# The start of a sixteen-batch kernel on one core: order of loads, number of staging buffers, and place of the late weights

## The edit

The chunks are put in a new order: shared expert, four chunks of four batches of x each, the experts, then the six others (qkv, proj, wx, wh, base, down). Four staging buffers are used instead of two: the two new ones lie in the space of `xw`. Each half of an expert's block is stored as soon as it is cut. While the experts are staged, batch 0 of the shared expert (steps 0 to 15) and the routing run. The blocks for batch 0 are loaded as soon as all blocks are stored and the choice is known. The loads of the late chunks and of the adapters (into three buffers) are issued behind them. PE makes the product of adapter e at step 18+2e of batch 0, DVE folds it at step 19+2e, and the late chunks are cast and cut in steps 43 to 46 of batch 0 and 18 to 31 of batch 1.

```diff
+        SLOTS = [raw_w[:, 0:W], raw_w[:, W:2 * W]] + [xw[:, n].rearrange("p g t b -> p (g t b)") for n in range(2)]
...
+        SUMS = range(len(chunks), len(chunks) + 4)
+        for n in range(4):
+            chunks.append((d["xT"][4 * n:4 * n + 4].rearrange("b p c t -> p b (c t)"), None, None, None, None))
+        EXPERTS = range(len(chunks), len(chunks) + 2 * E)
         for e in range(E):
...
+        QKV = len(chunks)
...
+            return SLOTS[i % len(SLOTS)][:, 0:n]
...
+        upconv = [x[:, 0:KC * (R + 1 + D)].rearrange("p (c n) -> p c n", c=KC)
+                  for x in (oT[:].rearrange("p q t -> p (q t)"), kT[:].rearrange("p q t -> p (q t)").bitcast(F32),
+                            qT[:].rearrange("p q t -> p (q t)").bitcast(F32))]
...
+        for e in range(EF):
+            PE_AT.setdefault(18 + 2 * e, []).append(("FD", e, 0))
+            DVE_AT.setdefault(19 + 2 * e, []).append(("FO", e, 0))
+        for n, (h, it) in enumerate(((43, 0), (45, 0), (18, 1), (22, 1), (28, 1), (30, 1))):
+            ACT_AT.setdefault(h, []).append(("WH", QKV + n, it))
+            DVE_AT.setdefault(h + 1, []).append(("WL", QKV + n, it))
...
             load_chunk(0)
             load_chunk(1)
+            x_load(0)
+            for dst, src in early_consts[0:2]:
+                sp.dma_start(dst, src).then_inc(s_early, 16)
+            load_chunk(2)
+            load_chunk(3)
...
+            for i in range(len(SLOTS), QKV):
+                free(i - len(SLOTS))
                 load_chunk(i)
+                if i - len(SLOTS) in EXPERTS:
+                    store_block(i - len(SLOTS))
+            for i in range(QKV - len(SLOTS), QKV):
+                free(i)
+                store_block(i)
...
             expert_load(0, 0)
             expert_load(0, 1)
+            for i in range(QKV, QKV + 4):
+                load_chunk(i)
+            sp.dma_start(conv_bias, d["cb"].rearrange("(o e) d -> o e d", o=1)).then_inc(s_cb, 16)
+            sp.dma_start(base_bias, d["bb"]).then_inc(s_cb, 16)
+            x_load(1)
+            for e in range(EF):
+                adapter_load(e)
+            expert_load(1, 0)
+
+            transfers(True, False, False, False, 1)
+            x_load(2)
+            for i in range(QKV + 4, NCH):
+                free(i - len(SLOTS))
+                load_chunk(i)
+            expert_load(2, 0)
...
+            def fold(e):
+
+                pe.wait_ge(s_cw[e % 3], 32 * (e // 3 + 1))
+                if e >= 1:
+                    pe.wait_ge(s_cd, 2 * e)
+                w = upconv[e % 3]
+                for c in range(KC):
+                    m = mm(h_bank[0:R + 1, 0:D], w[:, c, 0:R + 1], w[:, c, R + 1:], start=(c == 0),
+                           stop=(c == KC - 1))
+                m.then_inc(s_cp, 1)
...
+            pe.wait_ge(s_pool, ALL_FILLED)
+            pe.wait_ge(s_lo, 2)
+            for h in range(2 * HC):
+                moe(h, 0)
+            routing()
             phases(pe, emit)
...
+            cast(0)
+            cast(1)
+            act.wait_ge(s_early, 16 * len(early_consts))
+            A(small[:, 256:288], small[:, 0:32], ACT.Exp, scale=-1.0).then_inc(s_ga, 1)
+            for g in range(GROUPS):
+                for i in range(4):
+                    moe(("GE", 0, g, i), 0)
+            for i in EXPERTS[0:2]:
+                cast(i)
...
+            cut(0)
+            cut(1)
+            sum_x(SUMS[0])
+            sum_x(SUMS[1])
+            moe(("HL", 0, 0), 0)
+            constants()
+            moe(("HL", 0, 1), 0)
+            sum_x(SUMS[2])
+            moe(("HL", 0, 2), 0)
+            sum_x(SUMS[3])
+            moe(("HL", 0, 3), 0)
+            gate_inputs()
+            cut(EXPERTS[0])
+            logits()
+            cut(EXPERTS[1])
+            choose(0)
+            cut(EXPERTS[2])
+            choose(1)
+            cut(EXPERTS[3])
+            gate_table()
+            for i in EXPERTS[4:]:
+                cut(i)
             phases(dve, emit)
```

More of the change, by code:

```diff
@@ L182, in mixer_kernel @@
         NCH = len(chunks)
+        hi_count = [sum(n not in SUMS for n in range(i + 1)) for i in range(NCH)]
         def stage(i):
@@ L201, in columns @@
             return ap if i not in LSTM_CHUNKS else ap.rearrange("p (c n) -> p c n", c=KC)[:, :, part]
-        s_stage = [sem("s_stage0"), sem("s_stage1")]
+        s_stage = [sem(f"s_stage{n}") for n in range(4)]
         s_hi = sem("s_hi")
@@ L214, in mixer_kernel @@
         s_idx = sem("s_idx")
-        s_cw = sem("s_cw")
+        s_cw = [sem(f"s_cw{n}") for n in range(3)]
+        s_cb = sem("s_cb")
+        s_early = sem("s_early")
+        s_fold = sem("s_fold")
         s_cp = sem("s_cp")
@@ L344, in active @@
         def active(step, on):
-            moe, cut, early, late, res = on
+            moe, cut, early, late, res, start = on
             kind = step[0]
+            if kind in ("FD", "FO", "WH", "WL"):
+                return step[2] == start
+            if start == 0 and step[0:2] in (("GE", 0), ("HL", 0), ("YE", 0)):
+                return False
             if kind in ("GE", "HL") or (kind in ("YE", "AC") and step[1] < 2):
@@ L357, in lstm_step @@
         def lstm_step(seg, on):
-            _, _, _, late, res = on
+            late, res = on[3:5]
             if seg < FIRST:
@@ L424, in load_chunk, with x_load @@
                 src = chunks[i][0]
-                sp.dma_start(as_3d(stage(i), src), src).then_inc(s_stage[i % 2], 16)
+                sp.dma_start(as_3d(stage(i), src), src).then_inc(s_stage[i % 4], 16)
+            def x_load(b):
+                wait(sp, s_xs, b)
+                sp.dma_start(xt[:], d["xT"][bass.ds(b, 1)].rearrange("o p c t -> (o p) c t")).then_inc(s_xt, 16)
             load_chunk(0)
             load_chunk(1)
+            x_load(0)
[3 more added lines that the diff above has]
+            load_chunk(3)
+            for dst, src in early_consts[2:]:
+                sp.dma_start(dst, src).then_inc(s_early, 16)
             sp.wait_ge(s_pool, ROWS_CLEAR)
@@ L431, in _ @@
                 sp.dma_start(dst, src).then_inc(s_const, 16)
[L433 to L442, removed]
@@ L444, in _ @@
-            for i in range(2, NCH):
-                sp.wait_ge(s_hi, i - 1)
-                sp.wait_ge(s_lo, i - 1)
-                load_chunk(i)
[L449 to L466, removed]
+            def free(i):
+                sp.wait_ge(s_hi, hi_count[i])
+                sp.wait_ge(s_lo, i + 1)
@@ L516, in transfers, with adapter_load @@
                     residual_store(b - 3)
+            def adapter_load(e):
+                if e >= len(upconv):
+                    sp.wait_ge(s_cd, 2 * (e - len(upconv)) + 2)
+                sp.dma_start(upconv[e % 3][:, :, 0:R + 1], d["upT"][e]).then_inc(s_cw[e % 3], 16)
+                sp.dma_start(upconv[e % 3][:, :, R + 1:], d["convT"][e]).then_inc(s_cw[e % 3], 16)
             expert_load(0, 0)
             expert_load(0, 1)
+            for i in range(QKV, QKV + 4):
[12 more added lines that the diff above has]
+            expert_load(2, 0)
             sp.wait_ge(s_cd, 2 * EF)
+            sp.wait_ge(s_lo, NCH)
             sp.dma_start(adapters.bitcast(I32), hist_flat[:, 0:EF * EB].bitcast(I32)).then_inc(s_rd, 16)
             sp.wait_ge(s_rd, 16)
[L524 to L527, removed]
+            transfers(True, True, True, False, 2)
             with sp.Fori(3, B - 1) as b:
@@ L601, in _ @@
             mm = nc.tensor.matmul
[L604 to L628, removed]
             THREE = ((0, 0), (1, 0), (0, 1))
@@ L667, in moe, with routing @@
                         ins.then_inc(s_l2, 1)
+            def routing():
+                pe.wait_ge(s_early, 16 * len(early_consts))
+                pe.wait_ge(s_set, GATE_READY)
+                for g in range(3 * KC):
+                    mm(bA[0:B, 0:E], agg[:, g, :], gw[:, g, :], start=(g == 0), stop=(g == 3 * KC - 1))
+                for c in range(KC):
+                    m = mm(bB[0:B, 0:2 * E], silu[:, c, :], tw[:, c, :], start=(c == 0), stop=(c == KC - 1))
+                m.then_inc(s_gp, 1)
+                pe.wait_ge(s_set, TABLE_READY)
+                mm(bC[:, 0:B * 8], ones16[:], table[:].rearrange("p b n -> p (b n)"), start=True, stop=True
+                   ).then_inc(s_gp, 1)
+                pe.wait_ge(s_set, SETUP_DONE)
+            def fold(e):
[3 more added lines that the diff above has]
+                w = upconv[e % 3]
+                for c in range(KC):
+                    m = mm(h_bank[0:R + 1, 0:D], w[:, c, 0:R + 1], w[:, c, R + 1:], start=(c == 0),
+                           stop=(c == KC - 1))
+                m.then_inc(s_cp, 1)
             def qk_or_v(a, tt, cols, bank, off, n, start):
@@ L689, in att @@
                         wait(pe, s_exp, 16 * a)
+                        if on[5] == 1:
+                            pe.wait_ge(s_lo, QKV + 1)
                     qk_or_v(a, tt, 0, (bA, bB)[tt], 0, 2 * D, True).then_inc(s_qkv, 1)
```

(163 more changed lines are left out.)

83 lines of the change are left out of this document (20 added, 63 removed).

## The program it belongs to

```python
x = x + attention(mixture(x, cond))    # 16 batches of 256 x 256, float32
x = x + adapter_ffn(lstm(x, cond))     # the LSTM runs over the 256 positions

def mixture(x, cond):                  # D = 256, H = 1024, 4 experts, the best 2 of each batch
    gate_in = concat(mean(x), mean(parts 0+2 of x), mean(parts 1+2 of x))
    logits = (gate_in @ gate_w + gate_b) * (1 + scale(cond)) + shift(cond)
    # softmax, top 2, weights w[batch, expert]
    return shared_expert(x) + sum_e w[:, e] * mask[e] * expert_e(x)
def adapter_ffn(x):                    # 8 adapters, one chosen for each batch
    h = relu(x @ Wd + bd);  a = h @ Wu + bu;  y = a @ Wc + bc
    return x @ base_W.T + base_b + y   # Wu, Wc and the biases can be folded into one matrix
```

## Baseline

| | |
|---|---|
| time, median of 3 runs | 1699.83 us (1696.27 to 1702.05) |
| the profiled execution: time, span | 1699.41 us, 1697.8 us |
| busy over the span: PE, DVE, ACT | 77%, 61%, 54% |
| 0 to 140 us: PE, DVE, ACT busy | 16.34, 70.60, 28.59 us |
| 0 to 140 us: share of DMA busy, rate | 0.67, 215 GB/s |
| 140 to 183 us: PE busy | 38.11 us |
| 183 to 260 us: PE busy | 69.99 us |
| granted clock of PE up to 360 us, over the whole span | 1.00, 0.929 |

### One profiled run, no edit

One profiled execution on the slowest core, in us unless ns is written; L12 is line 12 of the kernel. 1 busy time (PEld: TensorE's weight loads), 2 busy tenths in 40 slices (PEclk: granted clock), 3 DMA queues, 4 the chain that ended last, 5 costly groups with the idle time before them and its releaser, 6 DMA issues.

```text
span 1697.8 us, 46309 instructions
## 1 busy us (share of the span) xinstructions
PE 1299.7 (77%) x17856; PEld 959.3 (57%) x17856; DVE 1038.4 (61%) x3178; ACT 917.2 (54%) x2130; POOL 9.2 (1%) x18
## 2 busy tenths in 40 slices
PE   0106989888878887989798987898788888775447
PEld 0004757666657665757566655666566666543434
DVE  5453555666756765767576766676576767654554
ACT  2123777666656665666566665666566666432211
POOL 1000000000000000000000000000000000000000
PEclk9999999999989999999999999999999999865655
DMA  5784222212111212222221222121212120001024
GB/s 169 254 269 162 106 75 101 77 58 76 58 27 58 75 53 72 64 70 64 72 64 70 64 71 65 58 76 58 77 58 76 64 64 15 14 24 41 8 69 135
DMA packets 114428, 132.94 MB, mean 78 GB/s; under 512 B 76788, under 2 KB 100998, under 8 KB 109320
## 3 DMA queue, kind: packets, MB, share of 16 engines
q1 hardware_dynamic: 114184, 129.69, 24.1%
HBM read 107.11 MB, written 22.57 MB: 76 GB/s over the span
## 4 chain that ended last, share of the span: by engine, by line
PE 42%; DVE 22%; issue 10%; ACT 10%; DVEq 1%; SPq 0%; ACTq 0%; DMA 0%
PE bank L649 7%; PE bank L663 6%; PE bank L817 5%; PE bank L829 4%; PE bank L834 4%; PE bank L764 3%; DVE mneg L1289 3%; DVE hh L1218 2%; PE bank L673 2%; PE bank L714 2%; DVE pre L1353 2%; DVE pre L1355 2%; ACT probs L999 2%; DVE prod L1359 2%; PE bank L793 2%
## 5 line engine op out<-in xcount | busy, mean ns | idle before, releaser
L1034 ACT ACTIVATE gates<-pre 128x128 f32<-128x128 f32 x256 | 80.3, 314 | 269.1 <-DVE pre L1355 267.6
L649 PE MATMUL bank<-xs,wsel 128*128 128x256 f16 x1536 | 203.3, 273 | 7.4 <-ACT hh L949 7.4
L829 PE MATMUL bank<-hs,lstm_w 128*128 128x16 f16 x4096 | 143.8, 171 | 84.8 <-DVE hs L1366 51.9
L663 PE MATMUL bank<-hh,wsel 128*128 128x256 f16 x1536 | 206.3, 278 | 0.0
L829 PEld LDWEIGHTS bank<-hs,lstm_w 128*128 128x128 f16 x4096 | 132.9, 97 | 117.1 <-DVE hs L1366 68.5
L1289 DVE TENSOR_REDUCE mneg<-bank 128x2 f32<-128x512 f32 x256 | 168.6, 686 | 45.8 <-PE bank L729 45.8
L1353 DVE TENSOR_TENSOR pre<-bank,xw 128x128 f32<-128x128 f32 x256 | 74.1, 290 | 195.1 <-PE bank L834 192.2
L1218 DVE TENSOR_TENSOR hh<-sq,hh 128x512 f16<-128x512 f32 x192 | 132.1, 688 | 86.2 <-ACT hh L949 86.2
L999 ACT ACTIVATE probs<-bank 128x512 f32<-128x512 f32 x256 | 140.5, 592 | 66.0 <-PE bank L764 54.1
L663 PEld LDWEIGHTS bank<-hh,wsel 128*128 128x128 f16 x1536 | 138.9, 99 | 38.6 <-issue 22.6
L649 PEld LDWEIGHTS bank<-xs,wsel 128*128 128x128 f16 x1536 | 134.9, 97 | 42.9 <-issue 17.2
(11 more groups left out here) (192 smaller groups left out, 2047.6 us busy)
## 6 DMA issues: line engine op xcount, KB each, us to landing
wsel<-expert_blocks SPq DMA_DIRECT2D x32, 2053.0 KB, 8.0
hist<-in_ew SPq DMA_DIRECT2D x8, 1024.0 KB, 7.3
expert_blocks<-wsel SPq DMA_DIRECT2D x4, 2048.0 KB, 14.0
xt<-in_xT SPq DMA_DIRECT2D x24, 256.0 KB, 2.7
xr<-in_xL SPq DMA_DIRECT2D x16, 256.0 KB, 2.8
mixed<-an SPq DMA_DIRECT2D x16, 256.0 KB, 2.1
an<-mixed SPq DMA_DIRECT2D x256, 16.0 KB, 1.9
resid<-yb SPq DMA_DIRECT2D x16, 256.0 KB, 2.3
```

Of the source, the lines that this page charges most:

```text
L649: ins = mm(bank[:, second * T:(second + 1) * T], w1[wp][:, c, ch * P:(ch + 1) * P], xs[:, xp, c, :], start=(second == 0 and k == 0 and c = ...
L663: ins = mm(y_bank[:, m * T:(m + 1) * T], w2[wp][:, ch, m * P:(m + 1) * P], hh[:, hp, ch, :], start=(ch == 0 and k == 0 and m == 0), stop=( ...
L829: mm(hb[:, g, 0:B], wl[1][1][:, cc, g * P:(g + 1) * P], last[:, 0, cc, prev, :], start=(g == 0 and cc == 0), stop=False, skip_group_check= ...
L1034: A(gates[:, 0:GC], pre[:], ACT.Tanh, scale=UN / 2).then_inc(s_sig, 1)
```

## Measured

New time over old: 0.977, so faster.

The changed kernel takes 1658.15 us (1656.02 to 1661.98); the kernel before, run beside it, 1698.15 us. The ratio is 0.977, with a 95% interval of 0.975 to 0.979. The profiled executions have spans of 1697.8 and 1660.2 us, 37.6 us apart; that of the changed kernel is the longest of its four.

A forecast was written before the change was run, and what follows sets the result against it. Staging all weights ahead of batch 1 was taken to set the end almost one for one. Batch 0 ends near 82 + 22 + 14 + 26 = 144 instead of 180.6; 36 - 3 = 33 us gained, 1666 us, range 1640 to 1686.

The forecast's parts named there:

- The gain ahead of the first expert: Start of the kernel: 23 MB at 0.3 MB/us, then 6 us for the first block; experts start 76 us sooner.
- The shared expert being hidden meanwhile: Start of the kernel: the shared expert runs hidden while weights are staged; no size of its own.
- The stall at the first fold: Batch 0: first adapters queue behind the second block and 3 MB of late weights, a stall of about 14 us.
- The eight folds: Batch 0: eight folds run in turn, 3.2 us each after cover by expert matmuls, 26 us in all.
- The late casts in batch 1: Batch 1: four late casts and cuts, up to 2.0 us on ACT and 2.29 on DVE, cost about 3 us.
- The way to end slower: Start: blocks alternate load and store at about the old pace, experts start at 135, 1706 us; chance of slower 0.04.

## Review

### Why the prediction was right

**The main cause.** The kernel became 40 us faster because the expert blocks of batch 0 could be loaded 65.1 us sooner (80.64 us instead of 145.77). The first matmul on an expert's weights came 69.3 us sooner, and 36 us of that were given back in batches 0 and 1. The 65.1 us have two parts. Before, 46.8 us lay between the last cut of an expert (99.01 us) and these loads, filled with late weights, the last sums of x and the choice; after, 8.9 us, the landing of the last stores: 37.9 us less. A further 27.2 us came from reaching the last cut sooner. With x and the choice alone put behind the experts, the kernel took 1674.20 us, 18 us of the gain lost; with two staging buffers instead of four 1667.27 us, 10 us lost. These are the two largest parts that were tested, and they need not add up. One part is read from the trace and tested by no run: before, SyncE stood 47.1 of the first 99 us until a fold was done, with the next chunk's load behind that wait, and in the changed kernel no adapter is in the start. What carried nothing: with the late weights put back into the start the kernel took 1653.26 us, no longer than the changed one, and with the shared expert of batch 0 run after the first block had landed 1656.22 us.

**The gain ahead of the first expert** was put at 76 us, from 23 MB at an estimated 0.3 MB/us and 6 us for the first block. It was 69.3. The rate was nearly right: the DMA engines moved 0.291 MB/us over the first 81 us. The block loads went out at 80.64 us, not 75 (23 MB at 0.3 is in fact nearer 77), and the first block took 8.3 us to its first matmul, not 6. The reason given for a rate below 0.34, the staging buffers, is only part of it: at the end of the staging two pairs of casts waited 18.6 us for stores to land, that is for the space of the high and low parts.

**"The shared expert being hidden meanwhile"** was true but worth nothing here. When it was run after the block had landed instead, it filled the wait for the first adapter and the time did not rise.

**The stall at the first fold** was put at 14 us, by queueing behind the second block and 3 MB of late weights. It was 11.53 us (5.5 MB at 0.34 is 16, less the slot and a half before the fold), and the mechanism is shown: with three adapters issued ahead of the blocks it vanished, and the kernel took 1645.41 us, 13 us less by the ratios.

**The eight folds** were put at 26 us and cost 17.6 (51.4 us from the first expert matmul to batch 1, less the 22.3 it took before, less 11.5 of stall). This is the term that was furthest off. It took the TensorE part of a fold at its length of before, 1.97 us; in the changed kernel only the first took that, the second 1.40 and the other six 1.05. The waits for VectorE's part were about 1 us each from the third fold on, as small as hoped. And about 3 of the 17.6 us are no folds at all: after the idle stretch 18 expert matmuls took 3.68 us and 12 took 2.77, where later ones take 2.13 and 1.47, at a granted clock of 0.61 from 89 to 104 us. The prediction had no term for that. With six of the folds taken out of batch 0 and the stall gone, that stretch fell from 51.4 to 27.0 us.

**The late casts in batch 1** were put at 3 us and cost 7.0. Their lengths were right, 2.0 us on ScalarE; what was missed is that the activations behind them wait, that TensorE then stands up to 3.46 us, and that it runs slower for a moment after that. Without these casts batch 1 took 7.0 us less.

The sum was 33 us of gain, 1666 us; 40 was measured. Each mechanism was found at work, but that the sum came this close is in part luck, since the sizes were off both ways: 6.7 us too much ahead of the first expert, 10.9 too much given back by stall and folds, 4.0 too little for the late casts. They cancel, and at the first matmul of batch 2 the changed kernel is 33.2 us ahead. The profiled spans add 4.4 us, which come in batches 4 to 6 with the lower granted clock of the kernel before in its profiled execution; that is read from the rows and tested by no run. The last 2.4 us lie between the spans and the medians.

The way to end slower, blocks alternating load and store at the old pace, did not come about: the last cut was done 27 us sooner. Its price doesn't follow from its terms either: 23 us gained and 40 given back is 17 us, 1717 us and not 1706.

### What to carry to other kernels

Before moving work out of a start, list what the first batch truly waits for, and look at what is still open when the last long transfer has landed: here a chain of small steps on x was worth more than the two added staging buffers, and the overlapped compute nothing, because it ended in the wait for a later load. Look also at what the issuing engine waits for: one wait for a small job holds every load that stands behind it. When work is moved behind the start, price it where it lands: a load is late by everything issued ahead of it on the same queue, and a 2 us cast in a busy engine's order costs the engines that wait behind it. Issue small loads that an early step needs ahead of large ones that a late step needs; here that alone was worth 13 us.

### What the runs showed of the hardware that was not expected

The matmuls of a fold took 1.97 us in all eight folds of the kernel before, where the granted clock is recorded as 1.00 (0 to 140 us), and 1.05 us in the changed kernel once TensorE had been busy, also at 1.00 (112 to 130 us). From the first real work on, the record of the changed kernel does follow the idle time. These are its stretches (busy us of PE, weight loads, DVE, ACT, POOL, then granted clock, DMA share, GB/s):

```profile
0.00:15.00 15.00, 0.53 (x3) 0.42 (x4) 6.35 (x6) 5.10 (x3) 11.36 (x18) 1.00 0.91 307
15.00:36.00 21.00, 15.59 (x111) 10.89 (x109) 18.07 (x38) 12.66 (x21) 0.00 (x0) 0.92 0.84 274
36.00:53.00 17.00, 0.79 (x2) 0.50 (x2) 14.81 (x47) 4.70 (x6) 0.00 (x0) 0.55 0.95 315
53.00:81.00 28.00, 0.00 (x0) 0.00 (x0) 8.99 (x4) 7.42 (x4) 0.00 (x0) 0.50 0.76 281
81.00:89.00 8.00, 0.04 (x1) 0.07 (x2) 0.00 (x0) 0.00 (x0) 0.00 (x0) 0.50 0.93 344
89.00:104.00 15.00, 3.63 (x18) 2.42 (x18) 0.00 (x0) 2.85 (x5) 0.00 (x0) 0.61 1.03 385
104.00:130.00 26.00, 19.86 (x118) 13.33 (x119) 16.54 (x39) 5.54 (x14) 0.00 (x0) 0.90 0.27 68
```

After its first work TensorE falls to 0.50, the level of 1.2 GHz, and the first fold takes 1.97 us. With the shared expert run later it had done almost nothing before 85 us; the record says 1.00 from 53 us on, and still 24 matmuls took 4.27 us there against 2.78 later. So a record of 1.00 ahead of the first real work of TensorE doesn't show that this work runs at full speed; the lengths of the matmuls do. The Trainium skill, in "TensorE: Matmul & The Clock Gate", Part 1, has an idle TensorE at 1.2 GHz by default and warns that clock records of a trace may be unreliable; the 1.97 us beside a recorded 1.00 agree with both.

The second thing: one small issue on SyncE's queue (8 KB of bias rows, in the changed kernel) took 4.60 us at 85.09 us, where the issues of large transfers just ahead of it took 0.47 to 0.62 us. The length goes with the place behind the block loads, not with the tensor. In the kernel with early adapters the same issue, made at 72.88 us, took 1.25 us, and the load of x, which there came next behind the two blocks and four chunks of weights, took 5.69 us at 85.78. With the late weights in the start the bias rows took 0.42 us at 90.96, and an adapter's load, the eighth issue behind the blocks, 4.87 us at 95.17. Why an issue is held there is not shown.
